# Dense stage: two low-rank products a tile in place of three, their halves stacked in 128 rows, the bias as two rows of the second

## The chip, the cores and the metric

The kernel runs on one core of one Trainium2 chip. Time is device microseconds of one execution. Before the change three runs gave a median of 734.65 us (734.34 to 735.71). One more execution was taken with the hardware profiler; every row below comes from that one.

## The reference, cut to what matters

Four layers follow each other on x of 4 x 512 tokens and 512 features: a mixture of four experts by token id, a mixture of eight by a router, an attention against the context, and a dense layer with a routed low-rank part. The change touches the last one:

```python
def _L1_ffn_ref(x, W_base, b_base, W_router, A_w, B_w):
    E, R, TOP_K = (8, 8, 2)
    SCALE = 16.0 / R
    y = jnp.einsum('bsd,od->bso', x, W_base) + b_base
    logits = jnp.einsum('bsd,ed->bse', x, W_router)
    topk_vals, topk_idx = jax.lax.top_k(logits, TOP_K)
    gates = jax.nn.softmax(topk_vals, axis=-1)
    h = jnp.einsum('bsd,erd->bser', x, A_w)
    expert_outs = jnp.einsum('bser,eor->bseo', h, B_w) * SCALE
    topk_outs = jnp.take_along_axis(expert_outs, topk_idx[..., None], axis=2)
    fused = jnp.sum(topk_outs * gates[..., None], axis=2)
    return y + fused
x = x + jnp.tanh(g_ffn[1]) * _L1_ffn_ref(_layernorm(x, axis=-1), ...)
```

The eight experts of rank 8 make 64 low-rank columns (LR = 64). A column of an expert that a token did not choose is zero.

## The kernel before, in words

Tokens are worked in 16 tiles of 128. Each engine (SP for loads and stores, GpSimd, ScalarE, VectorE, TensorE) has its own program, written in order by hand, with waits on semaphores; what stands behind a waiting instruction on its engine waits too.

A product in high precision is written as three products of type fp32r: with a = a_hi + a_lo and b = b_hi + b_lo it adds a_hi b_hi, a_hi b_lo and a_lo b_hi into the same PSUM bank (`three`, L1375 on). ScalarE makes the high half by a rounding copy, VectorE or GpSimd the low half by a subtraction.

Between the second mixture and attention SP loads `bws` (64 rows of the low-rank weights and one row of bias, L471) and the first half of the dense weights `wraw` (L472), waits for VectorE's first two sums (`x_sum`), and loads the second half (L474). ScalarE rounds them (L848, L851), VectorE subtracts (L1277, L1279) and only then, in its order, adds the rows of the second mixture, takes the statistics (`query_stats`, `query_mean`) and so lets GpSimd and ScalarE make the first query. Attention runs over pairs of heads: `step4(k, u)` in a first pass written out (k = 0, u from -2 to 7), a loop (k = 1 to 6) and a last pass, beside which the dense stage's first steps run.

The dense stage is a pipeline over tiles t, `step3(t)` on each engine:

- TensorE: at t % 4 == 1 first `router3` (12 products of 512 columns for the logits and low-rank columns of four tiles), then `lowT3(t)` (transposes the gated low-rank columns `low` into bank 4), `xT3(t + 7)`, `dense3(t + 1)` (12 products; it waits for `result` of three tiles before, whose bank it takes), `low_rank3(t)` (three products, bias as row 65), and after a router `columns3`.
- ScalarE: `lowT3(t)` (L876, the high half of the transposed columns), `xf3(t + 8)` (normalises), `xT3(t + 7)`, `columns3`, `gate3`.
- VectorE: `low3(t)` (L1347, the low half), `result(t - 1)` (L1343), `stats3(t + 9)`, `xT3(t + 7)` (L1298, the low half of a transposed tile), and at t % 4 == 2 `gate3` (L1317 to L1334): the two best experts of four tiles, their weights, and four multiplications that write `low`.
- GpSimd: the inverse deviations for `xf3`, and during attention the gathers and `add_attention` (L634) and the second half of `w_lo` (L647).
- SP stores `res`.

`low` has 128 columns of which 64 are used; the rest is cleared once (L1275). Row 64 of `lowT_hi` on is one, of `lowT_lo` zero (L1273, L1274).

## Time and profile before

| what | value |
|---|---|
| median of three runs | 734.65 us |
| the profiled execution | 733.07 us |
| its span, first to last instruction | 731.3 us |
| busy share of the span: TensorE, VectorE, ScalarE, GpSimd | 86%, 69%, 58%, 46% |
| mean granted TensorE clock | 0.949 |
| granted TensorE clock from 657 to 731 us | 1.00 |
| share of the chain that ended last: TensorE, VectorE | 72%, 11% |

The stages by time in the span: the first mixture and its routing up to about 225 us, the second mixture to 438 us, the way into attention to 451 us, attention to about 640 us, the dense stage to the end. The rows are read by what an engine waits for: a bracket at a row's end gives the idle time ahead of it and what ended it. Rows of a timeline merge like instructions that follow each other.

### The profile page before, as it was taken

To read this page: it belongs to the slowest core of one execution; us is meant where nothing else is said; L and a number is where in the kernel's file an instruction comes from. 1 tells how busy PE (TensorE), PEld (TensorE's weight loads), DVE (VectorE), ACT (ScalarE), POOL (GpSimd) and SP (SyncE) were. 2 spreads that over 40 slices of the span, in tenths; PEclk is the share of its full clock that TensorE was granted. 3 is DMA by queue.
4 is the path that set the end of the run, shared out by engine and by line. 5 is a ranking of instruction groups with operands and counts; after the bars stand their busy time and mean duration, and the time that the engine had idled before them with its cause. 6 is when DMAs were issued, how large, how long until landed. Compare 5 with 4: busy or idle time off the path is not lost.

```text
span 731.3 us, 16672 instructions
## 1 busy us (share of the span) xinstructions
PE 629.5 (86%) x4871; PEld 483.4 (66%) x4872; DVE 507.5 (69%) x981; ACT 420.7 (58%) x886; POOL 333.8 (46%) x396
## 2 busy tenths in 40 slices
PE   2499999947725999999999982899999999888997
PEld 2388888845525787878787861567667667666775
DVE  8545444416783888888888875787888887755653
ACT  4133333313583878787878753788778778643310
POOL 4422222128445767776767626374454531232200
PEclk9999999987956999999999996999999999899999
DMA  6256666629494323233323215645544521000112
GB/s 231 57 164 219 198 220 212 194 63 140 72 373 168 100 93 108 93 108 98 103 91 110 95 63 175 100 91 100 99 88 100 93 65 44 2 1 30 57 59 86
DMA packets 34719, 83.44 MB, mean 114 GB/s; under 512 B 4413, under 2 KB 4413, under 8 KB 33918
## 3 DMA queue, kind: packets, MB, share of 16 engines
q1 hardware_dynamic: 23518, 55.24, 22.4%
q0 software_dynamic: 11168, 27.79, 18.0%
q8 instruction: 16, 0.26, 0.2%
q14 instruction: 17, 0.14, 0.1%
HBM read 59.43 MB, written 23.59 MB: 114 GB/s over the span
## 4 chain that ended last, share of the span: by engine, by line
PE 72%; DVE 11%; issue 5%; POOL 4%; DMA 3%; ACT 3%; DVEq 0%; ACTq 0%; SPq 0%; POOLq 0%
PE bank L1384 39%; PE bank L1590 8%; PE bank L1559 7%; PE bank L1573 6%; PE bank L1536 4%; PE bank L1375 4%; POOL xs L548 2%; PE bank L1603 2%; POOL id L385 1%; PE bank L1510 1%; DMA xs<-y_dram,row 1%; DVE hT_lo L1177 1%; DVE pT L1236 1%; DVE st L973 1%; DVE from_e L954 1%
## 5 line engine op out<-in xcount | busy, mean ns | idle before, releaser
L588 POOL TENSOR_TENSOR w_lo<-w,w_hi 128x352 fp32r<-128x352 f32 x117 | 107.2, 945 | 50.2 <-ACT w_hi L758 50.2
L821 ACT ACTIVATE prob<-bank,negm 128x512 f32<-128x512 f32 x128 | 86.9, 687 | 33.4 <-DVE negm L1229 31.1
L1229 DVE TENSOR_REDUCE negm<-bank 128x1 f32<-128x512 f32 x128 | 81.7, 679 | 7.1 <-PE bank L1559 5.8
L1559 PE MATMUL bank<-kraw,xq 64*128 64x512 f32 x256 | 72.4, 639 | 13.8 <-ACT xq L809 13.8
L548 POOL DMA_INDIRECT xs<-y_dram,row x42 | 66.4, 1581 | 37.6 <-DMA y_dram<-ysb 23.1
L758 ACT ACTIVATE w_hi<-w 128x704 fp32r x78 | 61.7, 793 | 34.5 <-PE bank L1384 28.5
L527 POOL TENSOR_SCALAR ve<-mv 128x1 f32<-128x1 f32 x51 | 10.0, 195 | 128.2 <-DVE mv L1224 72.2
L1590 PEld LDWEIGHTS bank<-pT,vraw 128*64 128x64 f32 x1024 | 57.9, 140 | 12.2 <-issue 12.1
L1590 PE MATMUL bank<-pT,vraw 128*64 128x128 f32 x1024 | 63.8, 279 | 0.0
L1236 DVE COPY pT<-bank 128x512 f32<-128x512 f32 x64 | 43.9, 686 | 28.1 <-PE bank L1573 28.1
L1573 PEld LDWEIGHTS bank<-ident,prob 64*128 64x128 f32 x1024 | 38.0, 139 | 36.6 <-issue 36.6
L532 POOL DMA_INDIRECT xg<-x_in,tab x19 | 21.7, 1142 | 75.1 <-DVE xn L978 71.5
L1384 PE MATMUL bank<-w_hi,x2T_hi 128*128 128x352 f32 x156 | 54.4, 349 | 1.4 <-DVE x2T_lo L1153 1.4
L1164 DVE TENSOR_TENSOR w_lo<-w,w_hi 128x512 fp32r<-128x512 f32 x78 | 50.0, 678 | 1.4 <-ACT w_hi L764 1.3
L1384 PE MATMUL bank<-w_lo,x2T_hi 128*128 128x352 f32 x156 | 50.8, 326 | 0.0
L1384 PE MATMUL bank<-w_hi,x2T_lo 128*128 128x352 f32 x156 | 50.7, 325 | 0.0
L1573 PE MATMUL bank<-ident,prob 64*128 64x64 f32 x1024 | 45.9, 229 | 5.3 <-DVE pT L1236 2.1
L1159 DVE TENSOR_TENSOR w_lo<-w,w_hi 128x352 fp32r<-128x352 f32 x39 | 46.6, 1196 | 3.1 <-ACT w_hi L758 3.1
L764 ACT ACTIVATE w_hi<-w 128x512 fp32r x78 | 46.7, 624 | 1.8
L532 POOL DMA_INDIRECT xg<-xn_dram,tab x39 | 41.7, 1068 | 10.4 <-DVE grow L1148 4.8
L1030 DVE TENSOR_TENSOR aT_lo<-bank,aT_hi 128x512 fp32r<-128x512 f32 x19 | 13.1, 691 | 47.1 <-ACT aT_hi L690 47.1
L1153 DVE TENSOR_TENSOR x2T_lo<-bank,x2T_hi 128x512 fp32r<-128x512 f32 x39 | 27.0, 692 | 25.6 <-ACT x2T_hi L768 25.6
(242 smaller groups left out, 1678.8 us busy)
## 6 DMA issues: line engine op xcount, KB each, us to landing
y_dram<-ysb SPq DMA_DIRECT2D x58, 256.0 KB, 2.1
w<-w1T_in SPq DMA_DIRECT2D x8, 704.0 KB, 4.4
craw<-ctxT_in SPq DMA_DIRECT2D x4, 1024.0 KB, 8.2
xs<-x_in SPq DMA_DIRECT2D x8, 512.0 KB, 5.1
xn_dram<-xn SPq DMA_DIRECT2D x4, 1024.0 KB, 5.0
kraw<-ctx_in SPq DMA_DIRECT2D x16, 256.0 KB, 2.7
vraw<-ctxT_in SPq DMA_DIRECT2D x16, 256.0 KB, 2.7
out<-res SPq DMA_DIRECT2D x16, 256.0 KB, 2.0
```

What stands on the lines that cost most here:

```text
L532: pool.indirect_dma_start(out=buf(xg, b), out_offset=None, in_=src, in_offset=bass.IndirectOffsetOnAxis(ap=table[:, i:i + 1], axis=0)).the ...
L548: pool.indirect_dma_start(out=xs[:, t * D:(t + 1) * D], out_offset=None, in_=y_dram, in_offset=bass.IndirectOffsetOnAxis(ap=row, axis=0), ...
L588: pool.tensor_tensor(buf(w1_lo, i, H2), first_weights(e, i), f32(buf(w1_hi, i, H2)), ALU.subtract).then_inc(w1_lo_pool, 1)
L758: sc.activation(w1_hi[:, i * H2:(i + 2) * H2], first_weights(e, i, 2), copy).then_inc(w1_hi_done, 1)
L821: sc.activation(prob[:, j * S:(j + 1) * S], score_bank(u, r), ACT.Exp, bias=negm[:, j:j + 1], accum_out=esum[:, i:i + 1]).then_inc(s_exp, 1)
L1164: v.tensor_tensor(buf(w2_lo, i), second_weights(e, i), f32(buf(w2_hi, i)), ALU.subtract).then_inc(w2_lo_done, 1)
L1229: v.tensor_reduce(negm[:, m % RING:m % RING + 1], score_bank(u, r), X, ALU.max, negate=True).then_inc(s_max, 1)
L1236: v.tensor_copy(pT_half(u, 1), bank[5][:, :]).then_inc(pT_ready[1], 1)
L1384: ins = pe.matmul(dst, a, b, start=start and n == 1, stop=stop and n == 3 * len(pairs))
L1559: pe.matmul(score_bank(u, r), xq[head(r), t.b * D + i * P:t.b * D + (i + 1) * P], kraw[head(r), t.b * D:(t.b + 1) * D], start=True, stop=T ...
L1573: ins = pe.transpose(bank[4 + h][:, (r * KT + i) * DH:(r * KT + i + 1) * DH], prob[head(h), p:p + P], ident[head(h), head(h)])
L1590: ins = pe.matmul(bank[6 + t.b][head(r), q * P:(q + 1) * P], vraw[:, v:v + DH], pT_of(u, r, i), start=i == 0, stop=i == KT - 1)
```

## The change

`low` now holds the gated columns twice, in columns 0 to 63 and 64 to 127, so that their transpose has 128 rows. ScalarE writes the rounded high half of all 128 rows into `lowT_both` and, in a second copy, of the first 64 rows into `lowT_one`, whose other rows are one. VectorE then overwrites rows 64 to 127 of `lowT_both` by the low half. `bw_hi` holds the high half of the weights twice, in 128 rows; `bw_lo` holds their low half in 64 rows, the bias's high half in row 64, its low half in row 96 and zeros in the others. The products of a tile are `lowT_one` x `bw_lo` and `lowT_both` x `bw_hi`. TensorE waits for `lowT_one` ahead of the first and for the low half ahead of the second; the next transpose waits for both. SP loads the weights twice and the bias, broadcast to 64 rows, into a piece of `res` that is not yet in use.

```diff
-            sp.dma_start(bws[0:LR + 1, :], bw).then_inc(s_bw, 16)
+            for h in range(2):
+                sp.dma_start(bws[h * LR:(h + 1) * LR, :], bw[0:LR, :]).then_inc(s_bw, 16)
             sp.dma_start(wraw[:, w_half(0)], wall[:, w_half(0)]).then_inc(s_wall[0], 16)
             sp.wait_ge(x_sum, 2)
+            sp.dma_start(bias[LR:, :], bw[LR:LR + 1, :].to_broadcast([P - LR, D])).then_inc(s_bias, 16)
             sp.dma_start(wraw[:, w_half(1)], wall[:, w_half(1)]).then_inc(s_wall[1], 16)
...
-            sc.wait_ge(s_bw, 16)
-            sc.activation(bw_hi[0:LR + 1, :], bws[0:LR + 1, :], copy).then_inc(w_hi_done, 1)
+            sc.wait_ge(s_bw, 32)
+            sc.activation(bw_hi[:, :], bws[:, :], copy).then_inc(w_hi_done, 1)
...
                 if u == 2:
                     weights_hi(1)
+                    sc.wait_ge(s_bias, 16)
+                    sc.activation(bias_hi[LR:, :], bias[LR:, :], copy).then_inc(w_hi_done, 1)
...
-                sc.activation(lowT_hi[0:LR, :], bank[4][0:LR, 0:P], copy).then_inc(lowT_hi_done, 1)
+                sc.activation(lowT_both[:, :], bank[4][:, 0:P], copy).then_inc(lowT_hi_done, 1)
+                sc.activation(lowT_one[0:LR, :], bank[4][0:LR, 0:P], copy).then_inc(lowT_one_ready, 1)
...
-            v.memset(f32(lowT_hi[LR:P, :]), 1.0).then_inc(low_ones, 1)
-            v.memset(f32(lowT_lo[LR:P, :]), 0.0).then_inc(low_ones, 1)
-            v.memset(low[:, :], 0.0).then_inc(low_ones, 1)
+            v.memset(f32(lowT_one[LR:P, :]), 1.0).then_inc(low_ones, 1)
+            step(v.memset(f32(bw_lo[LR:P, :]), 0.0))
             v.wait_ge(w_hi_done, 1)
-            v.tensor_tensor(bw_lo[0:LR + 1, :], bws[0:LR + 1, :], f32(bw_hi[0:LR + 1, :]), ALU.subtract).then_inc(w_lo_done, 1)
+            v.tensor_tensor(bw_lo[0:LR, :], bws[0:LR, :], f32(bw_hi[0:LR, :]), ALU.subtract).then_inc(w_lo_done, 1)
...
             for u in range(-2, 8):
                 step4(0, u)
+            low_row = slice(LR + 32, LR + 33)
+            v.wait_ge(w_hi_done, 4)
+            v.tensor_copy(bw_lo[LR:LR + 1, :], f32(bias_hi[LR:LR + 1, :])).then_inc(w_lo_done, 1)
+            v.tensor_tensor(bw_lo[low_row, :], bias[low_row, :], f32(bias_hi[low_row, :]), ALU.subtract).then_inc(w_lo_done, 1)
...
-                    ins = v.tensor_tensor(buf(low, g % 2 * G4 + j, P)[:, 0:LR].rearrange("p (e r) -> p e r", e=E3),
-                                          columns[:, j, E3:].rearrange("p (e r) -> p e r", e=E3),
-                                          gsel[:, j].unsqueeze(2).to_broadcast([P, E3, R3]), ALU.mult)
+                    ins = v.tensor_tensor(buf(low, g % 2 * G4 + j, P).rearrange("p (h e r) -> p h e r", h=2, e=E3),
+                                          columns[:, j, E3:].rearrange("p (e r) -> p e r", e=E3).unsqueeze(1).to_broadcast([P, 2, E3, R3]),
+                                          gsel[:, j].unsqueeze(2).unsqueeze(1).to_broadcast([P, 2, E3, R3]), ALU.mult)
...
-                v.tensor_tensor(lowT_lo[0:LR, :], bank[4][0:LR, 0:P], f32(lowT_hi[0:LR, :]), ALU.subtract).then_inc(lowT_ready, 1)
+                v.tensor_tensor(lowT_both[LR:, :], bank[4][LR:, 0:P], f32(lowT_both[LR:, :]), ALU.subtract).then_inc(lowT_ready, 1)
...
                 if t:
                     pe.wait_ge(lowT_ready, t)
+                    pe.wait_ge(lowT_one_ready, t)
...
-                pe.wait_ge(lowT_ready, t + 1)
-                y = bank[5 + t % 3][:, :]
-                n = LR + 1
-                three([(lowT_hi[0:n], lowT_lo[0:n], bw_hi[0:n], bw_lo[0:n])], y, False).then_inc(y3_ready, 1)
+                y = bank[5 + t % 3][:, :]
+                pe.wait_ge(lowT_one_ready, t + 1)
+                pe.matmul(y, lowT_one[:, :], bw_lo[:, :], start=False, stop=False)
+                pe.wait_ge(lowT_ready, t + 1)
+                pe.matmul(y, lowT_both[:, :], bw_hi[:, :], start=False, stop=True).then_inc(y3_ready, 1)
...
-            pe.wait_ge(w_lo_done, 3)
-            pe.wait_ge(low_ones, 3)
+            pe.wait_ge(w_lo_done, 5)
+            pe.wait_ge(low_ones, 1)
```

## Rows read from the trace of the kernel before

**Rows 1.** Busy time by stretch: stretch, its us, each engine (instructions), clock, DMA.
```profile
476.17:487.26 11.09, 10.98 (x163) 7.58 (x164) 9.12 (x18) 9.01 (x23) 8.15 (x7) 1.00 0.52 100
...
586.22:598.08 11.86, 11.03 (x162) 7.58 (x164) 10.72 (x19) 9.31 (x25) 3.96 (x5) 1.00 0.39 82
```

**Rows 2.** Timeline: start us, us, engine, line, out<-in, [idle before]; TensorE, tile 13.
```profile
722.13 0.39 PE L1384 MATMUL bank<-bw_hi,lowT_lo 65*128 65x512 f32 x1
...
722.36 0.27 PE L1661 MATMUL bank<-ident,low 128*128 128x128 f32 x1
...
725.97 0.27 PE L1661 MATMUL bank<-ident,low 128*128 128x128 f32 x1
```

**Rows 3.** Timeline of TensorE, dense stage: its waits, and the starts behind them.
```profile
661.52 0.45 PE L1384 MATMUL bank<-xfT_hi,w_hi 128*72 128x512 f32 x1 [1.61 <-DVE xfT_lo L1298]
...
676.53 0.50 PE L1384 MATMUL bank<-bw_hi,lowT_hi 65*128 65x512 f32 x1 [0.35 <-DVE lowT_lo L1347]
...
677.34 0.27 PE L1661 MATMUL bank<-ident,low 128*128 128x128 f32 x1
...
681.46 0.45 PE L1384 MATMUL bank<-xfT_hi,w_hi 128*72 128x512 f32 x1
```

**Rows 4.** Timeline of VectorE, dense stage, around the second gate.
```profile
669.26 0.28 DVE L1347 TENSOR_TENSOR lowT_lo<-bank,lowT_hi 64x128 fp32r<-64x128 f32 x1 [1.83 <-ACT lowT_hi L876]
...
671.64 0.18 DVE L1317 TENSOR_REDUCE t<-lg 128x4 f32<-128x32 f32 x1
...
676.20 0.27 DVE L1347 TENSOR_TENSOR lowT_lo<-bank,lowT_hi 64x128 fp32r<-64x128 f32 x1
...
680.71 0.69 DVE L1298 TENSOR_TENSOR xfT_lo<-bank,xfT_hi 128x512 fp32r<-128x512 f32 x1 [0.28 <-ACT xfT_hi L870]
```

**Rows 5.** VectorE's groups by form, whole span: count | busy us, mean ns | idle before.
```profile
L978 DVE TENSOR_SCALAR xn<-xg,mv,rstd 128x512 f32<-128x512 f32 x19 | 10.2, 537 | 1.2 <-POOL rstd L529 1.2
...
L1334 DVE TENSOR_TENSOR low<-lg,t 128x64 f32<-128x64 f32 x16 | 2.5, 220 | 0.1
...
L1107 DVE TENSOR_TENSOR key<-scr,m 128x128 f32<-128x128 f32 x2 | 0.6, 291 | 0.1
```

**Rows 6.** Timeline, behind the last gate: `result(10)` and the first product of `dense3(13)`.
```profile
714.16 0.73 DVE L1343 SCALAR_TENSOR_TENSOR res<-bank,tg,xs 128x512 f32<-128x512 f32 x1
...
715.18 0.48 PE L1384 MATMUL bank<-w_hi,xfT_hi 128*128 128x512 f32 x1
```

**Rows 7.** Timeline of the way into attention.
```profile
438.99 0.41 SPq L471 DMA_DIRECT2D bws<-bw_in  x1
...
439.45 0.36 SPq L472 DMA_DIRECT2D wraw<-wall_in  x1
...
443.42 1.18 ACT L851 ACTIVATE w_hi<-wraw 128x1168 fp32r<-128x1168 f32 x1 [1.27 <-DMA wraw<-wall_in]
...
444.63 1.40 DVE L1279 TENSOR_TENSOR w_lo<-wraw,w_hi 128x1168 fp32r<-128x1168 f32 x1 [1.76 <-ACT w_hi L851]
...
451.53 3.68 PE L1559 MATMUL bank<-kraw,xq 64*128 64x512 f32 x8 [13.79 <-ACT xq L809]
```

**Rows 8.** Timeline of VectorE and GpSimd in attention, two places.
```profile
479.82 1.29 DVE L1229 TENSOR_REDUCE negm<-bank 128x1 f32<-128x512 f32 x2
...
480.81 1.91 POOL L634 TENSOR_TENSOR xs<-xs,av 128x512 f32<-128x512 f32 x1
...
589.18 1.87 POOL L634 TENSOR_TENSOR xs<-xs,av 128x512 f32<-128x512 f32 x1
...
589.66 1.43 DVE L1247 TENSOR_SCALAR inv<-esum,tgg 128x8 f32<-128x8 f32 x1
```

**Rows 9.** TensorE after a wait: its timeline, then stretches as in rows 1.
```profile
461.74 1.11 PE L1573 MATMUL bank<-ident,prob 64*128 64x64 f32 x16 [2.14 <-DVE pT L1236]
...
462.00:463.00 1.00, 1.00 (x18) 1.00 (x17) 0.79 (x3) 0.88 (x3) 0.61 (x1) 0.50 0.15 57
...
465.00:466.00 1.00, 1.00 (x20) 1.00 (x18) 0.93 (x2) 0.75 (x3) 0.00 (x0) 0.89 0.23 39
```

More of the change, by code:

```diff
@@ L271, in program @@
         low = sb(first_part, "low", [P, 2 * G4 * P])
-        lowT_hi = sb(first_part, "lowT_hi", [P, P], F32R)
-        lowT_lo = sb(first_part, "lowT_lo", [P, P], F32R)
+        lowT_both = sb(first_part, "lowT_both", [P, P], F32R)
+        lowT_one = sb(first_part, "lowT_one", [P, P], F32R)
         res = sb(first_part, "res", [P, 2 * D])
+        bias, bias_hi = res[:, 0:D], res[:, D:].bitcast(F32R)
         xq = sb(attention, "xq", [P, 2 * D])
@@ L294, in program @@
         s_c = [sem(f"s_c{i}") for i in range(E1)]
-        s_w2, s_bw, s_gw = map(sem, ("s_w2", "s_bw", "s_gw"))
+        s_w2, s_bw, s_bias, s_gw = map(sem, ("s_w2", "s_bw", "s_bias", "s_gw"))
         s_wall = [sem(f"s_wall{i}") for i in range(2)]
         s_iota, s_const, s_mhalf = map(sem, ("s_iota", "s_const", "s_mhalf"))
-        pool_step, dve_step, act_step = map(sem, ("pool_step", "dve_step", "act_step"))
+        pool_step, dve_step = map(sem, ("pool_step", "dve_step"))
         s_tanh = sem("s_tanh")
@@ L330, in program @@
             "s_max", "s_exp", "s_sum", "s_inv", "inv_done", "av_done", "x_added"))
-        w_hi_done, w_lo_done, low_ones = map(sem, ("w_hi_done", "w_lo_done", "low_ones"))
+        w_hi_done, w_lo_done, low_ones, lowT_one_ready = map(sem, ("w_hi_done", "w_lo_done", "low_ones", "lowT_one_ready"))
         raT_psum, raT_ready, f_stats, f_rstd, shift_ready, xf_ready, fT_psum, fT_hi, fT_ready, ra_ready, lg_ready, d_ready, g_exp, low_ready, \
@@ L1359, in step3 @@
                     gate3((t + 2) // G4)
-            v.wait_ge(low_ones, 3)
+            v.wait_ge(low_ones, 1)
             for u in range(10):
```

## Prediction

> **What bounds the kernel now.** I read three views in this order. First the busy time by stretch [rows 1]: in attention one pair of tiles takes 11.09 us and TensorE is busy for 10.98 of them, so a microsecond taken off the other engines there is worth nothing, and one added to them costs what goes beyond their slack. Then TensorE's timeline in the dense stage, the last 90 us. In a tile that waits for nothing the 512-column products start 0.23 us apart (722.36 - 722.13), and a whole tile of fifteen takes 3.61 us (725.97 - 722.36) [rows 2]. One product fewer in each of 16 tiles would be 16 x 0.23 = 3.7 us if TensorE never waited. It does wait [rows 3]: at 661.52 for the low half of the transposed tile 7, at 676.53 (and in the same way at 696.47, one row standing for both) for the low half of the low-rank columns. So third, VectorE's timeline around these waits [rows 4]: from `low3(2)` at 669.26 it runs without a gap into the gate of the next four tiles (671.64) and into `low3(3)` at 676.20; behind that stand `result(2)`, the statistics of tile 12, and through GpSimd and ScalarE the low half at 680.71, with which `router3(2)` starts at 681.46, 0.06 us after its end. In this stage TensorE and a chain through the gate take turns as the bound.
>
> **The dense stage.** The edit takes one product of 0.23 us from each tile and widens the four multiplications of each gate from 64 to 128 elements. By form these take 220 ns at 128x64 and 291 ns at 128x128 [rows 5]: 0.07 us more, four times, is 0.28 us for each of the four gates, on VectorE. The second ScalarE copy of a tile falls where ScalarE waits for TensorE or GpSimd, and I cost it at nothing; if that cover were gone it would be one small copy a tile. More contraction rows (128 for 65) I cost at nothing too: a product's pitch is the same 0.23 us in the dense product of 128 rows and in the low-rank one of 65. I follow the shift of TensorE (minus is earlier) tile by tile.
> - Start: `router3(1)` waits for a chain that stands behind the first gate, so it starts +0.28. Tile 0's saved product falls into the 1.61 us wait.
> - Tile 1 saves 0.23: +0.05 at the transpose of tile 2, from which `low3(2)` and the second gate hang. They end at +0.05 + 0.28 = +0.33.
> - Tile 3: its second product, which alone needs `low3(3)`, starts at 676.53 + 0.33 = 676.86. Behind a wait the next start came 0.81 us later with two products more [rows 3], so 0.81 - 0.46 = 0.35 with one: 677.21 instead of 677.34, -0.13.
> - Tile 4 brings -0.36, but `router3(2)` has its operand only at +0.33 [rows 3, 4]. What tiles 1 to 4 saved is gone there.
> - Tiles 5 to 7 repeat this: +0.10 at tile 6, the gate ends at +0.38, and tile 8 starts at -0.08.
> - Tiles 8 to 10 save 0.69: -0.54 at tile 10, from which the last gate hangs (it ends at -0.26), -0.77 at tile 11. Then a wait that is not late today: `dense3(13)`, at 715.18, needs `result(10)`, which VectorE starts at 714.16 for 0.73 us [rows 6]. It would end at 714.63, so the product starts at 714.69, -0.49.
> - Tiles 12 to 15 save 0.23 each: -1.41 at the end.
>
> So of 3.7 us some 1.4 are left. If the wider multiplications cost nothing, the same steps give -2.6.
>
> **The way into attention.** SP issues the load of the low-rank weights twice, ahead of the first half of the dense weights. Its first issue stood at 438.99 and the next at 439.45: 0.46 us later for `wraw`, which lands at 443.42, and behind it ScalarE's `w_hi`, VectorE's `w_lo` at 444.63 and, behind `w_lo` in VectorE's order, the sums and statistics without which no query and no score (451.53) starts [rows 7]. Nothing hides that. Bounds: 0.41 us, the issue alone, and 0.88 us, if the added 128 KB move at the rate at which the 584 KB of `wraw` came (443.42 - 439.45 = 3.97 us: 147 KB/us, 0.87 us, rounded up). I take 0.46, nearest to the queue's own rows. The bias load stands ahead of the second half of `wraw`, which is read some ten microseconds later; the memsets on VectorE (one smaller, one gone) end while it waits for ScalarE. These are free.
>
> **Inside attention.** ScalarE gains one copy behind `weights_hi(1)`; it has waits there for VectorE and TensorE, so nothing. VectorE gains a copy and a subtraction of 512 elements in one row, behind step 7 of the first pass, ahead of the two maxima at 479.82 [rows 8]. The subtraction is like VectorE's 128x512 at 680.71, 0.69 us [rows 4]; the copy lies between 0.34 (half of that) and the same 0.69, with a 128x512 of one source from SBUF at 0.54 [rows 5]. They overlap by about 0.09 each when run back to back (two maxima in 1.29 us). I take 1.15 us. What it costs TensorE is read from an accident at the same place in a later pair: at 589.66 an operation of VectorE took 1.43 us for its usual 0.23, 1.20 us late, and that pair took 11.86 us for 11.09 [rows 1, 8]. So 0.43 us are slack and the rest comes through: 1.15 - 0.43 = 0.72. Bounds: 0, if the first pass has more slack, and 0.95.
>
> **The sum.** On the profiled execution, 733.07 us with a span of 731.3: -1.41 + 0.46 + 0.72 = -0.23. The median of the runs shown, 734.65, is 1.58 above that execution; the shift carried over gives 734.4.
>
> **The rivals.**
> - *TensorE is the bound throughout.* For it: late tiles follow each other at 3.61 us without a wait [rows 2]. Then 3.7 - 1.2 = 2.5 us are gained, 732.1. Against it: the three waits of [rows 3], each with VectorE's chain behind it. 8%.
> - *The gate doesn't grow* (its multiplications are hidden by fixed costs): -2.6 + 1.2, 733.2. Against it: the two forms differ by 71 ns, which is plain. 10%.
> - *A lock between VectorE and GpSimd: slower.* At 589.18 GpSimd began an addition of 1.87 us, and VectorE's operation of 589.66 ended with it. The new copy and subtraction run from about 479.85 to 481.0; GpSimd's addition is shown from 480.81 for 1.91 us [rows 8]. If the subtraction comes second, it waits until 482.7, some 2.1 us, all of it beyond the slack: -0.23 + 2.1, 736.5, and more if a further operation of GpSimd also gets in first. It decides from the point at which VectorE is 0.2 to 0.4 us later against GpSimd than I work out. Against it: GpSimd's additions behind a gather show 1.9 us, and the queue wait at their front is in that. 10%. The Trainium skill, SBUF — State Buffer, "Who interferes with whom", has the mechanism: a VectorE instruction with two SBUF inputs, or in a two-port mode, contends with GpSimd for a shared port pair, and the later one blocks for the whole instruction. By that rule the time is this rival's if the order is the wrong one; the row at 589.66 agrees.
> - *The clock: slower.* After 2.1 us without work (to 461.74) the granted clock fell to half for about four microseconds [rows 9]. In front of `router3(1)` the wait was 1.61 us [rows 3] and the clock stayed full; it grows by 0.28 and by a product that is now earlier, to about 2.2. If the clock falls there, some eight products at twice the pitch cost 2 us: 736.4 at most, 736.2 with the slack of tile 3. 13%.
>
> **How the numbers follow.** The likeliest case, 59%, is 734.4, its own range 733.4 to 735.3 from the bounds above. The range leaves out the first rival and the lock, 18%: the case's lower bounds together with an unwidened gate reach 732.5, the clock 736.2. A difference of 0.2% (1.5 us) is about what a measurement of this kernel can tell from none. Faster by more: the first rival, most of the second, some of the likeliest: 0.22. Slower by more: the lock, half of the clock, a little of the likeliest: 0.19. Within: 0.59.
>
> **What would show it.** `router3(2)` no earlier against the stage's start than before, with VectorE's low half just ahead of it; `dense3(13)` behind a `result`; the gate's multiplications at 0.29 us; `wraw` half a microsecond later against the first issue; the second pair of attention near 11.8 us. Wrong if the tiles 1 to 7 keep their 0.23 each, if the pair shows 11.1 or 13, or if the granted clock falls in the dense stage.

## The result, and the profile after

The changed kernel takes 742.75 us (median of five runs, 738.96 to 744.28) against 734.82 us for the kernel before: a ratio of 1.0096, interval 1.0069 to 1.0123. It is slower by about 7 us by the ratio; the forecast was 734.4 with a range up to 736.2. The profiled execution is the fastest of the five, 738.96 us with a span of 737.2 us, 5.9 us more than the span before (731.3); the other four, 741.02 to 744.28 us, had a mean granted clock of 0.939 to 0.949, this one 0.951. What the medians lose beyond the 5.9 us is seen in no trace. Everything below compares profiled executions by stage, and kernels by their ratios. The ratios are of fast executions: one of the twelve of the run with the narrow gate below, 938.94 us at a mean granted clock of 0.652, is left out as slow.

Nearly all of the 5.9 us (5.81) is found by subtracting the same events of the two traces:

| stage, and the event that ends it | before | after | change |
|---|---|---|---|
| end of the second mixture | 437.73 | 437.37 | -0.36 |
| way into attention, first score | 451.53 | 451.92 | +0.75 |
| first pass up to the second pair | 476.17 | 476.43 | -0.13 |
| second pair | 487.26 | 493.64 | +6.12 |
| rest of attention, start of `router3(0)` | 645.21 | 650.34 | -1.25 |
| transpose of tile 1 of the dense stage | 664.36 | 671.10 | +1.61 |
| end of the last product | 727.90 | 733.71 | -0.93 |

The second pair carries more than the whole loss. The busy time by stretch of the changed kernel (columns as in [rows 1]) gives this pair, and two microseconds at the second router to which I come back:

```profile
476.43:493.64 17.21, 12.32 (x162) 8.54 (x164) 15.11 (x20) 8.79 (x23) 8.12 (x7) 0.90 0.34 64
...
667.00:668.00 1.00, 1.00 (x3) 0.62 (x4) 0.00 (x0) 0.00 (x0) 1.00 (x1) 0.50 0.00 0
668.00:669.00 1.00, 1.00 (x4) 0.58 (x3) 0.00 (x0) 0.00 (x0) 0.02 (x1) 0.50 0.00 0
```

The -1.25 us of the rest of attention is no gain of the change. Of it 1.24 lie in the last pair, 13.96 us from one `av` to the next before and 12.72 after; in the profiled execution before the granted clock was 0.50 there, 1.00 at the same place after. In a second execution of the kernel before, at the end of the experiments, this pair takes 12.71 us too. The same columns, from the kernel before:

```profile
636.00:642.00 6.00, 5.04 (x41) 4.54 (x42) 4.53 (x11) 2.92 (x6) 2.00 (x6) 0.50 0.00 0
```

The pair that took 11.09 us with TensorE busy for 10.98 [rows 1] takes 17.21 with TensorE busy for 12.32, while VectorE, not TensorE, is busy for most of it (15.11). So of the 6.12 us of the pair 4.78 are idle time of TensorE (4.89 for 0.11), and 1.34 are longer busy time. The timeline of the changed kernel shows on what VectorE is busy:

```profile
480.09 1.57 POOL L551 DMA_INDIRECT xs<-y_dram,row  x1 [0.30 <-issue]
480.13 0.42 DVE L1292 CAST bw_lo<-res 1x512 fp32r<-1x512 f32 x1
480.58 5.55 DVE L1293 TENSOR_TENSOR bw_lo<-res 1x512 fp32r<-1x512 f32 x1
481.06 1.90 POOL L637 TENSOR_TENSOR xs<-xs,av 128x512 f32<-128x512 f32 x1
482.29 3.29 POOL L650 TENSOR_TENSOR w_lo<-wraw,w_hi 128x1168 fp32r<-128x1168 f32 x1
486.16 1.29 DVE L1235 TENSOR_REDUCE negm<-bank 128x1 f32<-128x512 f32 x2
487.03 0.69 ACT L824 ACTIVATE prob<-bank,negm 128x512 f32<-128x512 f32 x1 [7.43 <-DVE negm L1235]
489.11 1.12 PE L1582 MATMUL bank<-ident,prob 64*128 64x64 f32 x16 [4.88 <-ACT pT L832]
489.99 2.05 PE L1568 MATMUL bank<-kraw,xq 64*128 64x512 f32 x4
```

The subtraction of one row, put at 0.69 us, lasts 5.55. It ends at 486.13, 0.55 us behind the end of GpSimd's half of `w_lo` (482.29 + 3.29 = 485.58): as I read it, it has stood behind GpSimd's addition and then behind the next operation of GpSimd as well. I read this from the ends; the rows of GpSimd overlap (its addition is shown until 482.96, `w_lo` from 482.29), so their starts do not tell which engine came first. The maxima (the operations at 479.82 before [rows 8]), ScalarE's exponents and TensorE's transposes follow one another late, and TensorE comes out of its 4.88 us without work at a granted clock of 0.50 (489 to 492 us): four scores take 2.05 us, 1.11 in the kernel before.

The way into attention (SPq is SP's queue; answers to [rows 7]):

```profile
438.63 1.20 SPq L473 DMA_DIRECT2D bws<-bw_in  x2
439.88 0.58 SPq L474 DMA_DIRECT2D wraw<-wall_in  x1
443.83 1.18 ACT L854 ACTIVATE w_hi<-wraw 128x1168 fp32r<-128x1168 f32 x1 [1.02 <-DMA wraw<-wall_in]
451.92 3.42 PE L1568 MATMUL bank<-kraw,xq 64*128 64x512 f32 x8 [14.54 <-ACT xq L812]
```

From the first issue for `bws` to that of `wraw` are 1.25 us, 0.46 before: +0.79, which the first score shows as +0.75.

In the dense stage, TensorE's waits stand where the prediction has them (answers to [rows 3]), and VectorE's part (answers to [rows 4, 5]) has grown. TensorE first, then VectorE, then VectorE's group by form:

```profile
666.94 0.70 PE L1393 MATMUL bank<-xfT_hi,w_hi 128*72 128x512 f32 x1 [1.92 <-DVE xfT_lo L1307]
...
683.58 0.50 PE L1687 MATMUL bank<-bw_hi,lowT_both 128*128 128x512 f32 x1 [0.92 <-DVE lowT_both L1356]
683.92 0.27 PE L1671 MATMUL bank<-ident,low 128*128 128x128 f32 x1
688.63 0.46 PE L1393 MATMUL bank<-xfT_hi,w_hi 128*72 128x512 f32 x1 [0.76 <-DVE xfT_lo L1307]
```

```profile
682.30 0.90 DVE L1343 TENSOR_TENSOR low<-lg,t 128x128 f32<-128x128 f32 x4
683.23 0.29 DVE L1356 TENSOR_TENSOR lowT_both<-bank,lowT_both 64x128 fp32r<-64x128 f32 x1
683.55 0.75 DVE L1352 SCALAR_TENSOR_TENSOR res<-bank,tg,xs 128x512 f32<-128x512 f32 x1
...
685.16 0.66 DVE L1307 TENSOR_TENSOR xfT_lo<-bank,xfT_hi 128x512 fp32r<-128x512 f32 x1
685.85 0.29 DVE L1356 TENSOR_TENSOR lowT_both<-bank,lowT_both 64x128 fp32r<-64x128 f32 x1
```

```profile
L1343 DVE TENSOR_TENSOR low<-lg,t 128x128 f32<-128x128 f32 x16 | 3.6, 286 | 0.1
```

From VectorE's timeline in the kernel before, `result` behind the `low3` of [rows 4], and `low3` behind `xT3`:

```profile
676.40 0.73 DVE L1343 SCALAR_TENSOR_TENSOR res<-bank,tg,xs 128x512 f32<-128x512 f32 x1
...
677.99 0.66 DVE L1298 TENSOR_TENSOR xfT_lo<-bank,xfT_hi 128x512 fp32r<-128x512 f32 x1
678.57 0.27 DVE L1347 TENSOR_TENSOR lowT_lo<-bank,lowT_hi 64x128 fp32r<-64x128 f32 x1
```

The wait of tile 3 grew from 0.35 to 0.92 us, and `router3(2)`, which started 0.06 us behind its operand before, now waits 0.76 us for the same operand. A gate's multiplication takes 286 ns for 220. And `low3` has changed its neighbours: `result` starts 0.32 us behind its start (683.55 - 683.23), 0.20 before (676.40 - 676.20); and where `low3` follows `xT3` it starts 0.69 us behind it (685.85 - 685.16), 0.58 before (678.57 - 677.99).

### The profile page after: what moved, and what is told of

The parts are those of the page before. It is cut to its first block, busy times and chain, and to the rows that moved or that the text cites. A ratio compares the mean times of both kernels' runs of the same rounds, so it can differ in the third digit from the quotient of the medians.

```text
span 737.2 us, 16661 instructions
## 1 busy us (share of the span) xinstructions
PE 625.2 (85%) x4855; PEld 478.9 (65%) x4856; DVE 516.3 (70%) x982; ACT 423.6 (57%) x903; POOL 334.7 (45%) x396
## 4 chain that ended last, share of the span: by engine, by line
PE 68%; DVE 13%; issue 7%; POOL 5%; DMA 3%; ACT 3%; DVEq 1%; ACTq 0%; SPq 0%; POOLq 0%
PE bank L1393 36%; PE bank L1568 7%; PE bank L1599 7%; PE bank L1582 5%; PE bank L1545 4%; PE bank L1384 4%; POOL xs L551 3%; PE bank L1612 2%; POOL id L386 1%; PE bank L1519 1%; DVE st L979 1%; DVE hT_lo L1183 1%; DMA xs<-y_dram,row 1%; DVE pT L1242 1%; DVE res L1352 1%
## 5 line engine op out<-in xcount | busy, mean ns | idle before, releaser
L1599 PEld LDWEIGHTS bank<-pT,vraw 128*64 128x64 f32 x1024 | 56.2, 137 | 12.2 <-issue 12.1
L1599 PE MATMUL bank<-pT,vraw 128*64 128x128 f32 x1024 | 62.2, 274 | 0.0
```

What stands on the lines that cost most here:

```text
L1599: ins = pe.matmul(bank[6 + t.b][head(r), q * P:(q + 1) * P], vraw[:, v:v + DH], pT_of(u, r, i), start=i == 0, stop=i == KT - 1)
```

## The experiments

My theory on seeing the result: the lock between VectorE and GpSimd, one of the rivals, on a longer chain than I had priced, makes nearly the whole loss; the rest is the entry and VectorE's growth in the dense stage. Rivals: the one-row operations are slow in themselves; the loss is spread and the long subtraction only a symptom; the half clock at the second router is a price of the change. Times are ratios to the kernel before, run beside them on the same chip; as the runs stand on several chips, I compare them by these ratios.

| run | ratio, interval | second pair, us | tiles 4 to 12, us |
|---|---|---|---|
| before, profiled | 1 | 11.09 | 37.81 |
| the change | 1.0096, 1.0069 to 1.0123 | 17.31 | 37.80 |
| before + the two operations | 1.0089, 1.0060 to 1.0117 | 17.19 | 37.81 |
| change, a copy for the subtraction | 1.0072, 1.0049 to 1.0094 | 17.01 | 37.79 |
| change, `w_lo` later | 1.0040, 1.0023 to 1.0057 | 14.62 | 37.82 |
| change, bias operations late | 1.0018, 1.0001 to 1.0034 | 11.08 | 37.81 |
| before + wide gate | 1.0012, 1.0001 to 1.0022 | 11.09 | 38.30 |
| bias late, narrow gate | 1.0001, 0.9988 to 1.0014 | 11.07 | 37.28 |
| bias late, loads later | 1.0029, 1.0013 to 1.0045 | 11.07 | 37.79 |
| bias late, narrow gate, loads later | 0.9998, 0.9979 to 1.0017 | 11.08 | 37.26 |
| bias late, narrow gate, halves exchanged | 0.9980, 0.9965 to 0.9994 | 11.08 | 36.63 |
| the same, bias operations in the first pass | 0.9972, 0.9957 to 0.9987 | 10.94 | 36.64 |
| the same, loads later | 0.9958, 0.9944 to 0.9972 | 11.41 | 36.62 |

(The second pair is taken here between the starts of VectorE's multiplications `av` of the first two pairs, tiles 4 to 12 between the starts of their transposes.)

**The two operations alone, in the kernel before.**

```diff
+            row, spare = slice(LR, LR + 1), res[:, :].bitcast(F32R)
+            v.tensor_copy(spare[row, 0:D], bws[row, :])
+            v.tensor_tensor(spare[row, D:], bws[row, :], f32(bw_hi[row, :]), ALU.subtract)
             with v.Fori(1, HEADS // 4 - 1) as k:
```

> The kernel before, with nothing of the change but the two operations at the same place in VectorE's order: a copy and a subtraction of the bias row, from the rows loaded at the start, into a piece of res that nobody reads. Lock theory: the subtraction takes about 5.5 us again, the second pair of attention about 17 us in place of 11.1, and the time is 739 to 741 us (734.8 + 5 to 6). Rival (the loss of the change is spread over its other parts, and the long subtraction is only a symptom): subtraction short, or long but covered, and the time at most 735.6 us (+0.72, the sum of my forecast).

Timeline of this run:

```profile
482.36 0.42 DVE L1286 CAST res<-bws 1x512 fp32r<-1x512 f32 x1
482.70 5.67 DVE L1287 TENSOR_TENSOR res<-bws,bw_hi 1x512 fp32r<-1x512 f32 x1
...
483.31 1.89 POOL L634 TENSOR_TENSOR xs<-xs,av 128x512 f32<-128x512 f32 x1
484.53 3.28 POOL L647 TENSOR_TENSOR w_lo<-wraw,w_hi 128x1168 fp32r<-128x1168 f32 x1
```

The subtraction takes 5.67 us and the kernel 741.20 us (ratio 1.0089): two operations on one row, with nothing else of the change, cost nearly what the change costs. The loss is not spread. Here these two wait for no semaphore, so no wait written into the program holds them.

**The two operations at another place.**

```diff
-            v.wait_ge(w_hi_done, 4)
-            v.tensor_copy(bw_lo[LR:LR + 1, :], f32(bias_hi[LR:LR + 1, :])).then_inc(w_lo_done, 1)
-            v.tensor_tensor(bw_lo[low_row, :], bias[low_row, :], f32(bias_hi[low_row, :]), ALU.subtract).then_inc(w_lo_done, 1)
             with v.Fori(1, HEADS // 4 - 1) as k:
                 for u in range(8):
                     step4(k, u)
+            v.wait_ge(w_hi_done, 4)
+            v.tensor_copy(bw_lo[LR:LR + 1, :], f32(bias_hi[LR:LR + 1, :])).then_inc(w_lo_done, 1)
+            v.tensor_tensor(bw_lo[low_row, :], bias[low_row, :], f32(bias_hi[low_row, :]), ALU.subtract).then_inc(w_lo_done, 1)
...
+                if g == 0:
+                    pe.wait_ge(w_lo_done, 5)
...
-            pe.wait_ge(w_lo_done, 5)
```

> The changed kernel, with VectorE's two bias operations (copy and subtraction of one row) moved from the end of the first pass of attention to the end of the loop over passes, where GpSimd has nothing to do for some 7 us; TensorE waits for them only ahead of the first router. Theory (lock: the subtraction, with two operands in SBUF, stood behind GpSimd's addition and its half of w_lo, 5.55 us): at the new place the subtraction takes 0.4 to 0.7 us, the second pair of the first stretch goes back from 17.2 to about 11.1 us, and the time falls by about 6 us against the changed kernel, to 734 to 737 us, near the kernel before. Rival (a row of one partition is slow in itself, or the wait for ScalarE's bias copy costs it): the subtraction is again 5 us long wherever it stands, and the time stays at 739 us or more.

Timeline of this run, at the old place and at the new one:

```profile
483.05 1.91 POOL L637 TENSOR_TENSOR xs<-xs,av 128x512 f32<-128x512 f32 x1
483.26 0.68 DVE L1242 COPY pT<-bank 128x512 f32<-128x512 f32 x1
483.86 1.28 DVE L1235 TENSOR_REDUCE negm<-bank 128x1 f32<-128x512 f32 x2
484.28 3.31 POOL L650 TENSOR_TENSOR w_lo<-wraw,w_hi 128x1168 fp32r<-128x1168 f32 x1
485.06 0.68 DVE L1223 BATCH_NORM_STATS2 st<-xs 128x6 f32 x1
...
614.95 0.42 DVE L1295 CAST bw_lo<-res 1x512 fp32r<-1x512 f32 x1
615.40 0.69 DVE L1296 TENSOR_TENSOR bw_lo<-res 1x512 fp32r<-1x512 f32 x1
```

The same subtraction takes 0.69 us where GpSimd is idle, the second pair 11.08, and the time is 736.29 us. So it is neither the row nor a wait for ScalarE's bias copy. Two more things are to be seen. Beside the same two operations of GpSimd VectorE's copy from PSUM and its statistics (which read `xs` in SBUF) keep their 0.68 us, two maxima their 1.28: GpSimd doesn't hold up everything. And the late place is not free: the pair there takes 11.58 us for 11.01, 0.57 for 1.11 us of VectorE's work.

**Which operations wait.**

```diff
-            v.tensor_tensor(bw_lo[low_row, :], bias[low_row, :], f32(bias_hi[low_row, :]), ALU.subtract).then_inc(w_lo_done, 1)
+            v.tensor_copy(bw_lo[low_row, :], f32(bias_hi[low_row, :])).then_inc(w_lo_done, 1)
```

> The changed kernel with the subtraction replaced by a second copy of the same row (one operand in SBUF in place of two, same destination row; the bias's low half is left out of the result, its high half counted twice). Lock theory, in the form that only an operation with two operands in SBUF needs the common port: the copy takes about 0.42 us beside GpSimd's work, like the first one, the second pair is back at 11 to 12 us and the time at 734 to 737.5 us. Rival (any operation of VectorE at that moment waits, the first copy was merely ahead of the lock): the second copy is 3 to 5.5 us long and the time stays at 738 us or more.

Timeline of this run:

```profile
480.70 0.42 DVE L1292 CAST bw_lo<-res 1x512 fp32r<-1x512 f32 x1
481.15 5.30 DVE L1293 CAST bw_lo<-res 1x512 fp32r<-1x512 f32 x1
481.65 1.90 POOL L637 TENSOR_TENSOR xs<-xs,av 128x512 f32<-128x512 f32 x1
482.88 3.27 POOL L650 TENSOR_TENSOR w_lo<-wraw,w_hi 128x1168 fp32r<-128x1168 f32 x1
```

My form of the theory fell: in the timeline above a copy with one operand in SBUF waits just as long, 5.30 us, and the ratio stays at 1.0072. Its twin 0.45 us earlier took 0.42. At 0.42 us the second copy would have ended at 481.57, ahead of the shown start of the addition (481.65), so whatever held it was there before the addition's row begins. The rival that everything waits is not right either, by the 0.68 us statistics of the run before. What remains: a subtraction of two SBUF operands and a plain copy from SBUF to SBUF wait, operations that read PSUM or make statistics do not. The Trainium skill, SBUF — State Buffer, "Who interferes with whom", draws this line: besides instructions with two SBUF inputs, a copy or cast in a two-port mode contends for the shared pair, while one SBUF input outside such a mode does not. The 5.30 us and the 0.68 us agree with it; that the copy ran in such a mode is not shown by any row here.

GpSimd's gather ahead of the addition (the `DMA_INDIRECT` at 480.09 in the changed kernel) is a further rival. Alone a gather did not hold such an operation: in the run with everything together, below, VectorE adds two operands in SBUF at 460.71 (L1223) in 0.68 us while a gather runs from 460.49 to 462.03. What takes hold so early, when an addition follows a gather, stays open.

**Half of GpSimd's work away.**

```diff
-                if t == 2:
+                if t == 4:
                     pool.wait_ge(w_hi_done, 3)
                     pool.tensor_tensor(w_lo[:, w_half(1)], ...)
```

> The changed kernel with GpSimd's half of w_lo moved behind a later addition (two tiles on), so that only one of GpSimd's two operations stands in the way of the subtraction. Lock theory: the subtraction ends about 0.5 us behind GpSimd's addition, at about 483.4 us in place of 486.1, so it takes 2.3 to 2.9 us in place of 5.55; the second pair is shorter by 2.6 to 3.3 us and the time falls by 2.5 to 4 us against the changed kernel (739 to 740). Rival (the wait ends by something else, such as the gather's transfers or the addition alone): the subtraction is as long as before, or short at once.

Timeline of this run:

```profile
481.99 2.95 DVE L1293 TENSOR_TENSOR bw_lo<-res 1x512 fp32r<-1x512 f32 x1
482.48 1.89 POOL L637 TENSOR_TENSOR xs<-xs,av 128x512 f32<-128x512 f32 x1
```

The subtraction ends at 484.94, 0.57 us behind the addition's end at 484.37, and lasts 2.95 us, in place of 5.55. The pair is 2.7 us shorter; the ratio is 0.0056 (4 us) lower, and the time, 737.68 us, below the 739 to 740 expected, so 1.4 us of the gain are not in the pair, a difference that the intervals cover. By the pair the further operation behind the addition was worth under half of its loss, by the ratio somewhat more.

**The gate alone, in the kernel before.** Only the four multiplications of a gate are those of the change.

```diff
-                    ins = v.tensor_tensor(buf(low, g % 2 * G4 + j, P)[:, 0:LR].rearrange("p (e r) -> p e r", e=E3),
+                    ins = v.tensor_tensor(buf(low, g % 2 * G4 + j, P).rearrange("p (h e r) -> p h e r", h=2, e=E3),
...
```

> The kernel before with nothing of the change but the gate's multiplications over 128 columns (the second 64 are read by nobody). Theory (gate chain bound): each multiplication 286 ns in place of 220, four of them 0.90 us in place of 0.63; tiles 4 to 12 take 38.2 to 38.5 us in place of 37.81, and the dense stage 0.5 to 0.9 us more in all. Rival (TensorE is the bound there, VectorE's growth is covered): 37.8 to 37.9 us and no change of the time. It also gives one more look at the clock at the second router, in a kernel without the two products: the full clock there if the change is what makes it fall.

287 ns each; the tiles with a gate behind them (3, 7, 11) take 4.93, 4.93 and 3.83 us for 4.67, 4.66 and 3.61. Tiles 4 to 12 take 38.30 us, and the ratio is 1.0012: the gate is on the path with nearly its whole growth (0.26, 0.27 and 0.22 us for four times 67 ns), as forecast.

**A narrow gate, with `low3` across rows.** The bias operations stand late and the gate's lines are those of the kernel before; ScalarE's copies change as well, so this is not the gate alone.

```diff
-                sc.activation(lowT_both[:, :], bank[4][:, 0:P], copy).then_inc(lowT_hi_done, 1)
                 sc.activation(lowT_one[0:LR, :], bank[4][0:LR, 0:P], copy).then_inc(lowT_one_ready, 1)
+                sc.wait_ge(lowT_one_ready, t + 1)
+                sc.activation(lowT_both[0:LR, :], f32(lowT_one[0:LR, :]), copy).then_inc(lowT_hi_done, 1)
...
-                v.tensor_tensor(lowT_both[LR:, :], bank[4][LR:, 0:P], f32(lowT_both[LR:, :]), ALU.subtract).then_inc(lowT_ready, 1)
+                v.tensor_tensor(lowT_both[LR:, :], bank[4][0:LR, 0:P], f32(lowT_one[0:LR, :]), ALU.subtract).then_inc(lowT_ready, 1)
```

> As the run with the bias operations late, but the gate's multiplications write 64 columns again, ScalarE first writes the high half once (lowT_one) and copies it within SBUF to lowT_both, and VectorE writes the low half from rows 0 to 63 into rows 64 to 127 of lowT_both. Theory (in the groups of tiles with a gate VectorE's chain is the bound, and the wider gate's some 0.25 to 0.35 us a gate eat what TensorE saves): tiles 4 to 12, by the start of their transposes, take 37.1 to 37.4 us in place of 37.81, and the whole is 0.5 to 0.9 us shorter than with the wide gate. Rival (TensorE's longer chain from transpose over two copies to the second product is the bound): 37.8 us or more, as the second copy now waits for the first.

Tiles 4 to 12 take 37.28 us, and the ratio falls from 1.0018 to 1.0001, 1.2 us, with intervals that overlap; 0.85 us of it are found between tile 1 and the end (61.81 for 62.66). Yet a group of four (tile 1 to tile 5) still takes 20.09 us, 19.93 in the kernel before: with the gate as before, something else in VectorE's chain had grown. The timeline of this run shows where, around `low3`:

```profile
681.36 0.66 DVE L1308 TENSOR_TENSOR xfT_lo<-bank,xfT_hi 128x512 fp32r<-128x512 f32 x1
682.05 0.28 DVE L1357 TENSOR_TENSOR lowT_both<-bank,lowT_one 64x128 fp32r<-64x128 f32 x1
682.37 0.75 DVE L1353 SCALAR_TENSOR_TENSOR res<-bank,tg,xs 128x512 f32<-128x512 f32 x1
```

**The halves exchanged.** The high half in rows 64 to 127, the low one, VectorE's, in rows 0 to 63 (`bw_hi` is the same in both halves).

```diff
-                sc.activation(lowT_both[0:LR, :], f32(lowT_one[0:LR, :]), copy).then_inc(lowT_hi_done, 1)
+                sc.activation(lowT_both[LR:, :], f32(lowT_one[0:LR, :]), copy).then_inc(lowT_hi_done, 1)
...
-                v.tensor_tensor(lowT_both[LR:, :], bank[4][0:LR, 0:P], f32(lowT_one[0:LR, :]), ALU.subtract).then_inc(lowT_ready, 1)
+                v.tensor_tensor(lowT_both[0:LR, :], bank[4][0:LR, 0:P], f32(lowT_one[0:LR, :]), ALU.subtract).then_inc(lowT_ready, 1)
```

> As the run with the narrow gate (bias operations late), with the two halves of lowT_both exchanged: ScalarE copies the high half to rows 64 to 127 and VectorE writes the low half to rows 0 to 63. Theory (VectorE's operation that writes rows 64 to 127 does not overlap its neighbours: 0.69 and 0.32 us from start to start before and behind it, against 0.58 and 0.20 in the kernel before): those distances return to 0.58 and 0.20, and tiles 4 to 12 take 36.9 to 37.15 us in place of 37.28, some 0.2 to 0.4 us less in the dense stage. Rival (the distances come from the data's way, ScalarE's second copy or the bank): 0.69 and 0.32 stay, and 37.28.

Timeline of this run, the same three operations:

```profile
682.95 0.66 DVE L1308 TENSOR_TENSOR xfT_lo<-bank,xfT_hi 128x512 fp32r<-128x512 f32 x1
683.52 0.27 DVE L1357 TENSOR_TENSOR lowT_both<-bank,lowT_one 64x128 fp32r<-64x128 f32 x1
683.72 0.73 DVE L1353 SCALAR_TENSOR_TENSOR res<-bank,tg,xs 128x512 f32<-128x512 f32 x1
```

From start to start these are 0.57 and 0.20 us, 0.58 and 0.20 in the kernel before; the run ahead of it had 0.69 and 0.32. The group takes 19.67 us, tiles 4 to 12 take 36.63 (more gained than expected), and the kernel is faster than before for the first time (0.9980). The Trainium skill, VectorE: DVE Perf Modes, "Two Vector instructions with no wait between them", has a model by which an instruction is held until every earlier one has finished when its output, or an input, starts in another quadrant of 32 partitions than the last output into, or the first input from, the same memory before it. The rows agree with it: with rows 64 on `low3` and its successor start 0.03 to 0.04 us behind the end of the operation ahead, with rows 0 on 0.07 to 0.09 us before it.

**The loads behind `wraw`.** The low-rank weights and the bias are loaded behind both halves of `wraw`, rounded inside the first pass, and subtracted at the late place, three operations there in place of two.

```diff
-            for h in range(2):
-                sp.dma_start(bws[h * LR:(h + 1) * LR, :], bw[0:LR, :]).then_inc(s_bw, 16)
             sp.dma_start(wraw[:, w_half(0)], wall[:, w_half(0)]).then_inc(s_wall[0], 16)
             sp.wait_ge(x_sum, 2)
             sp.dma_start(wraw[:, w_half(1)], wall[:, w_half(1)]).then_inc(s_wall[1], 16)
+            sp.dma_start(bias[LR:, :], bw[LR:LR + 1, :].to_broadcast([P - LR, D])).then_inc(s_bias, 16)
+            for h in range(2):
+                sp.dma_start(bws[h * LR:(h + 1) * LR, :], bw[0:LR, :]).then_inc(s_bw, 16)
...
+                if u == 4:
+                    sc.wait_ge(s_bw, 32)
+                    sc.activation(bw_hi[:, :], bws[:, :], copy).then_inc(w_hi_done, 1)
```

> As the run with the bias operations late, but the low-rank weights and the bias are loaded behind both halves of wraw, rounded inside attention (ScalarE, steps 2 and 4 of the first pass) and subtracted at the end of the loop over passes. Theory (the second load's issue and the 128-row copy stand on the way into attention): from the end of the second mixture to the first score 12.9 to 13.8 us in place of 14.55, and the time 0.7 to 1.5 us less than with the bias operations late alone. Rival (the way in is set by the second half of wraw or by GpSimd's gathers): at least 14.4 us and no gain.

The way in is shorter, 12.85 us for 14.55, yet the ratio is 1.0029 (736.38 us), no lower than without it (1.0018): a miss. Of the stretches from one `av` to the next that with the late operations takes 12.32 us for 11.58, the third and fourth and every second one behind them 0.04 to 0.21 us more, and the last 13.51 for 12.78, part of it at half clock. What lengthens the pairs in the loop stays open.

Both edits together, the loads later and the narrow gate:

> The bias operations late, the narrow gate and the later loads together. If the three causes are apart and add up: 1.2 to 2.4 us less than with the bias operations late alone (736.3), so 733.9 to 735.1, within 0.2% of the kernel before or a little faster. If the entry and the dense stage do not carry their shares: 736 us.

735.37 us, a little above the first forecast and below the second; the ratio, 0.9998, is that of the narrow gate without the later loads (1.0001). The narrow gate carries its share, the entry does not.

**Where the bias operations fit.** They move into step 5 of the first pass, behind the statistics.

```diff
                     query_stats(tile(k, u // KT + 2))
+                if isinstance(k, int) and (k, u) == (0, 5):
+                    bias_low()
```

> As the run with the exchanged halves, with VectorE's two bias operations moved from the end of the loop over passes (where the pair took 11.58 in place of 11.01 us) into step 5 of the first pass, where VectorE waits 1.5 us for TensorE and GpSimd has nothing to do. Theory: copy 0.42 and subtraction 0.69 us, no pair of heads longer than in the kernel before, 0.57 us less than with them late; 733.0 to 734.2 us. Rival (the first pass has no slack there, or GpSimd's gathers hold the port): the first or second pair grows by 0.5 us or more.

Timeline of this run:

```profile
472.67 0.69 DVE L1224 BATCH_NORM_STATS2 st<-xs 128x6 f32<-128x512 f32 x1
473.38 0.42 DVE L1285 CAST bw_lo<-res 1x512 fp32r<-1x512 f32 x1
473.83 0.69 DVE L1286 TENSOR_TENSOR bw_lo<-res 1x512 fp32r<-1x512 f32 x1
474.75 0.69 DVE L1243 COPY pT<-bank 128x512 f32<-128x512 f32 x1 [0.23 <-PE bank L1587]
```

They are covered: VectorE still waits 0.23 us for TensorE behind them, and the time, 732.52 us, is a little below the 733.0 to 734.2 expected. From the first score to the first `av` are 26.12 us, 26.01 before, the second pair takes 10.94 and the pair of the late place 11.03. The medians, 732.52 and 732.66, can't tell the 0.57 us expected.

**All together, and the loads later.**

```diff
-            v.memset(f32(lowT_one[LR:P, :]), 1.0).then_inc(low_ones, 1)
+            v.memset(f32(lowT_one[LR:P, :]), 1 / 32).then_inc(low_ones, 1)
...
+            sp.dma_start(bias[0:LR, :], bw[0:LR, :]).then_inc(s_bias, 16)
+            sp.dma_start(bias[LR:, :], bw[LR:LR + 1, :].to_broadcast([P - LR, D])).then_inc(s_bias, 16)
...
+                v.tensor_tensor(bw_lo[:, :], bias[:, :], f32(bias_hi[:, :]), ALU.subtract).then_inc(low_ones, 1)
...
+                    sc.activation(bw_lo[LR:LR + 32, :], bias[LR:LR + 32, :], copy).then_inc(w_lo_done, 1)
```

> As the run before it, and the low-rank weights and the bias loaded behind both halves of wraw into one piece, rounded by ScalarE in steps 2, 4 and 6 of the first pass, with one subtraction of 128 rows by VectorE in step 5; the rows of the bias stand 32 times, against rows of 1/32 in lowT_one. Expected if the shorter way in (12.9 in place of 14.55 us from the second mixture to the first score) is kept through attention: 731.5 to 733 us, 1 to 1.7 less than the run before it, and faster than the kernel before. Rival (the loop gives it back, as the run with the later loads showed: +0.4 us in the pairs 3 and 4 and in every second one): 733 to 734.5 us.

12.65 us for the way in, no pair of the loop longer but the second (11.41, where ScalarE's last copy stands), 731.05 us, ratio 0.9958 (0.9944 to 0.9972): faster than both kernels, by about 3 us against the one before.

**The kernel before, once more.**

> The kernel before, unchanged, once more. If the half clock at the second router (4.16 in place of 2.84 us for router and weight loads in the changed kernel) belongs to the execution and not to the change, it can show here: 8.5 to 9.5 us between the transposes of tiles 0 and 1 in place of 7.1. If it belongs to the change: 7.1 us and the full clock again. One look can show the first, but not prove the second.

From this run's timeline of TensorE the first product of `router3(1)`, and from its busy time by stretch two microseconds behind it:

```profile
660.58 0.65 PE L1384 MATMUL bank<-xfT_hi,w_hi 128*72 128x512 f32 x1 [1.60 <-DVE xfT_lo L1298]
```

```profile
661.00:663.00 2.00, 2.00 (x6) 1.18 (x5) 0.00 (x0) 0.00 (x0) 0.40 (x1) 0.50 0.00 0
```

That is half clock at the second router, in the unchanged kernel, behind a wait of 1.60 us; the first execution waited 1.61 [rows 3] and kept the full clock. Tile 0 to tile 1 takes 8.66 us in place of 7.10. The runs with three products and extra work show it too (8.66 and 9.46). So it comes and goes with the execution, and these executions show no price of the change in it. The first execution had its half clock in the last pass instead: its last pair took 13.96 us, 12.71 here. Between the two profiled executions compared above, the loss at the second router and the gain in the last pair nearly cancel.

## Why the prediction was wrong, by its own steps

- *Inside attention, the step that failed.* The forecast took the subtraction as "VectorE's 128x512 at 680.71, 0.69 us" and came to +0.72. Measured: 5.55 us and +6.12. Unobstructed, the 0.69 was right, and the pair where it stood so grew by 0.57 us, between the bounds 0 and 0.95. What was wrong is that it was counted as unobstructed. The argument against the lock, that GpSimd's addition is really later than its row shows, so that both operations slip in first, did not hold: the copy slipped in, the subtraction did not. Nor was VectorE late against GpSimd: the copy stood at 480.13 where 479.85 was worked out, the addition at 481.06 where 480.81 was taken, both some 0.25 to 0.28 later. The order of the rows was the one forecast, and the lock came all the same.
- *The lock, the rival that came true.* It had 10% and a price of 2.1 us, "and more if a further operation of GpSimd also gets in first". The further operation, `w_lo`, 3.29 us, stood in GpSimd's program directly behind (L647), and behind 4.88 us without work TensorE's granted clock fell to 0.50. The rows of after give the price that was due: 4.78 us of idle time on TensorE and 1.34 of work at half clock (four scores 2.05 for 1.11 us, sixteen transposes 1.12 for 0.72), together the 6.12. VectorE's maxima came 6.03 us behind the start of the copy (486.16 - 480.13), so by my estimate some 1.25 us of that was covered at this place, more than the 0.43 of slack that the forecast took from a later pair.
- *The Trainium skill's rule* (SBUF — State Buffer, "Who interferes with whom") was weighed in the prediction and fits what the runs show. It says that the one that comes later is blocked for the whole instruction; here it was blocked for two in a row, 5.55 us, and for 2.95 us where one of them was moved away.
- *The way into attention.* +0.46 forecast, bounds 0.41 to 0.88; +0.75 measured. The term was mis-sized: I took one more issue at 0.41 to 0.46, but the two issues took 1.20 us. In four executions with the old loads the way in took 13.10 to 13.80 us, in seven with the new ones 14.55 to 15.41, on average 1.2 us more.
- *The dense stage.* The structure held: the wait of tile 3, the router no earlier, `dense3(13)` behind `result(10)` (it waits 0.18 us for it at 722.16). From tile 1 to the end the forecast was -1.69 (from +0.28 to -1.41), of the 3.45 that 15 products would save; -0.93 was measured. The gate's part was right in kind, its size somewhat less: 1.2 forecast, 0.85 between wide and narrow, 0.75 for three gates in the kernel before. Not seen at all was `low3` in rows 64 to 127: 1.03 us (61.81 to 60.78 between narrow and exchanged). With both the group of tiles 1 to 5 took 20.37 us, 0.44 more than before, where the forecast had 0.05 (from +0.28 to +0.33). With a narrow gate and rows 0 on, 2.76 of the 3.45 us are kept (63.54 to 60.78).
- *The clock at `router3(1)`.* It fell, as the rival said, at that place, for +1.33 us (1.61 less the 0.28 forecast) where 1.8 to 2 were put. But the kernel before does the same in another execution, and fell at the last pass in the one that was read for the forecast, so it does not explain the loss.
- *The gate doesn't grow, TensorE bound throughout:* both fell, by 286 ns and by the waits.

## What to carry to other kernels

Before an operation on VectorE is put beside GpSimd's work, ask whether its operands are all in SBUF, read what GpSimd has in its program from there on, and price the sum of all that stands back to back, not only the first operation. Here a row of 512 elements waited as long as that sum; the same two operations cost 6 us at one place, 0.57 at a second and nothing that a pair shows at a third. Where VectorE is the bound, the partitions in which an operation starts are part of its price.

## What the runs showed of the hardware that was not expected

- A waiting operation of VectorE is not next in turn: it stood behind GpSimd's addition and then behind the operation that followed it (5.55 us with two, 2.95 with one).
- One copy from SBUF to SBUF of a single row waits like a subtraction with two operands (5.30 us), and did so before the addition's row begins; a gather of GpSimd alone let an addition with two operands in SBUF through in 0.68 us.
- Exchanging which half of 128 rows VectorE writes takes 0.12 us off each distance around a 64x128 operation, and 0.42 us off a group of four tiles (20.09 to 19.67).
- Two executions of one kernel, with waits of 1.61 and 1.60 us ahead of the same product, ran on at 1.00 and at 0.50 of the clock.
